# Norm 1 from a feature-major copy of x, its statistics spread by two transfers

### What does this kernel compute?

```python
def _layernorm(x, axis=-1, eps=1e-05):
    m = jnp.mean(x, axis=axis, keepdims=True)
    v = jnp.var(x, axis=axis, keepdims=True)
    return (x - m) / jnp.sqrt(v + eps)
...
    gate = jnp.einsum('bsd,hd->bsh', x, wg)
    up = jnp.einsum('bsd,hd->bsh', x, wu)
    h = jax.nn.silu(gate) * up
    return jnp.einsum('bsh,dh->bsd', h, wd)
...
    x = x + 0.5 * _L0_ffn_ref(_layernorm(x, axis=-1), L0_ffn_w_gate, L0_ffn_w_up, L0_ffn_w_down)
    x = x + _L0_attn_ref(_layernorm(x, axis=-1), L0_attn_wq_w, L0_attn_wq_b, L0_attn_wk_w, L0_attn_wk_b, L0_attn_wv_w, L0_attn_wv_b)
    x = x + 0.5 * _L0_ffn_ref(_layernorm(x, axis=-1), L0_ffn_w_gate, L0_ffn_w_up, L0_ffn_w_down)
```

### What was edited?

A second copy of x of batch 1, with features on partitions, is made on the host and loaded. The statistics of norm 1 are still made from the token-major x. GpSimd issues a transfer that stores mean and inverse deviation of a half to DRAM, and SyncE one that loads them as rows onto all partitions. VectorE subtracts and multiplies, and the high and low parts are made from the result in SBUF. The steps are reordered around it.

```diff
 PLAN = steps_of("""
-    warm 22, norm 0 0, warm 8, part 0 0, norm 0 1, part 1 0, part 0 1, part 1 1, chunk 2, chunk 3, norm 1 0, norm 1 1,
-    chunk 4, chunk 5, chunk 6, chunk 7, down 0 0, down 0 1, down 0 2, down 0 3, chunk 8, chunk 9, chunk 10, norm 2 0,
+    warm 22, norm 0 0, warm 8, part 0 0, norm 0 1, part 1 0, part 0 1, part 1 1, chunk 2, chunk 3, chunk 4, chunk 5,
+    part 6 0, part 6 1, chunk 7, down 0 0, down 0 1, down 0 2, down 0 3, chunk 8, chunk 9, chunk 10, norm 2 0,
...
     "scalar": steps_of("""
...
-    down_weight_hi 0, hidden_hi 2, norm_hi 1 0, silu 4, hidden_hi 3, norm_hi 1 1, silu 5, hidden_hi 4,
+    hidden_hi 2, turned_x_hi 0, silu 4, hidden_hi 3, down_weight_hi 0, turned_x_hi 1, silu 5, hidden_hi 4,
...
     "vector": steps_of("""
-    statistics 0 0, normalise_early 0 0, statistics 0 1, norm_lo 0 0, normalise_early 0 1, norm_lo 0 1,
-    statistics 1 0, hidden 0, statistics 1 1, hidden 1, normalise_early 1 0, normalise_early 1 1, hidden 2, hidden 3,
-    norm_lo 1 0, norm_lo 1 1, hidden 4, hidden 5, hidden 6, hidden 7, fed 0 0, fed 0 1, statistics 2 0, fed 0 2,
+    statistics 0 0, normalise_early 0 0, statistics 0 1, norm_lo 0 0, normalise_early 0 1, statistics 1 0,
+    norm_lo 0 1, statistics 1 1, hidden 0, hidden 1, hidden 2, centre 0, scale 0, hidden 3, turned_x_lo 0, centre 1,
+    scale 1, hidden 4, turned_x_lo 1, hidden 5, hidden 6, hidden 7, fed 0 0, fed 0 1, statistics 2 0, fed 0 2,
...
     "gpsimd": steps_of("""
-    inverse_std 0 0, inverse_std 0 1, inverse_std 1 0, inverse_std 1 1, hidden_lo 0, hidden_lo 1, hidden_lo 2,
+    inverse_std 0 0, inverse_std 0 1, inverse_std 1 0, spread 0, inverse_std 1 1, spread 1, hidden_lo 0, hidden_lo 1, hidden_lo 2,
...
+        x_turned_sb = rope_sb
+        stats_rows = [prob[:, 1], turned_qk[:, 1, 1]]
+        stats_dram = nc.dram_tensor("stats_dram", (2, P, HALF_TILES * 2), F32).ap()
...
+            def load_stats(wait, half):
+
+                wait(stats_stored[half], 16, 16)
+                sp.dma_start(stats_rows[half], stats_dram[half].rearrange("p f -> (p f)").partition_broadcast(P)).then_inc(stats_loaded[half], 16)
...
                 load_gate_up(2)
+                load_x(1, 1)
                 load_gate_up(3)
-                load_x(1, 1)
                 load_gate_up(4)
                 load_gate_up(5)
-                sp.dma_start(down_int, w_down).then_inc(down_loaded, 16)
+                load_x_turned()
...
+                load_stats(wait, 0)
+                if run == 0:
+                    sp.dma_start(down_int, w_down).then_inc(down_loaded, 16)
+                load_stats(wait, 1)
+                if run == 0:
+                    load_last()
+
+                wait(normed, 2 * TURNED_BY_LOAD + 2, HALF_NORMS)
+                sp.dma_start(rope_sb[:], rope).then_inc(rope_loaded, 16)
...
+                def spread(half):
+
+                    wait(rstd_ready, 2 * TURNED_BY_LOAD + half + 1, HALF_NORMS)
+                    pool.dma_start(stats_dram[half], mean_var[:, half].rearrange("p u s -> p (u s)")).then_inc(stats_stored[half], 16)
+
                 def hidden_lo(m):
-                    if m == 0:
-
-                        wait(normed, 2 * NORM_OF_STREAM[1] + 2, HALF_NORMS)
...
+                def turned_x_hi(half):
+
+                    wait(normed, 2 * TURNED_BY_LOAD + half + 1, HALF_NORMS)
+                    nc.scalar.activation(norm_tokens(xt_hi, TURNED_BY_LOAD, half), xn[:, half], ACT.Copy).then_inc(turned_x_hi_ready, 1)
...
+                def centre(half):
+
+                    wait(x_turned_loaded, 16, 16)
+                    wait(stats_loaded[half], 16, 16)
+                    wait(turned, TURNS["norm", TURNED_BY_LOAD - 1, half] + 1, len(TURNS))
+                    nc.vector.tensor_tensor(by_tile(xn[:, half]), by_tile(x_turned_sb[:, :, half * HALF_TOKENS:(half + 1) * HALF_TOKENS]),
+                                            rows_of(half, 0), ALU.subtract).then_inc(first_tile_normed, 1)
+
+                def scale(half):
+
+                    wait(first_tile_normed, 2 * TURNED_BY_LOAD + half + 1, HALF_NORMS)
+                    nc.vector.tensor_tensor(by_tile(xn[:, half]), by_tile(xn[:, half]), rows_of(half, 1), ALU.mult).then_inc(normed, 1)
+
+                def turned_x_lo(half):
+
+                    wait(turned_x_hi_ready, half + 1, 2)
+                    nc.vector.tensor_tensor(norm_tokens(xt_lo, TURNED_BY_LOAD, half), xn[:, half],
+                                            norm_tokens(xt_hi, TURNED_BY_LOAD, half).bitcast(F32), ALU.subtract).then_inc(turned_x_lo_ready, 1)
...
-                        if h < 2:
+                        if h < 2 and n == TURNED_BY_LOAD:
+                            wait(turned_x_hi_ready, halves[-1] + 1, 2)
+                        elif h < 2:
                             wait(turned_hi, TURNS["norm", n, halves[-1]] + 1, len(TURNS))
...
+    turned = x[TURNED_BY_LOAD::BATCHES].reshape(CORES, P, TILES, DC, P).transpose(0, 4, 3, 2, 1).reshape(CORES, P, DC, TOKENS)
```

More of the change, by code:

```diff
@@ L193, with build @@
 NORMALISED_BY_VECTOR = [0, 1, 3]
+TURNED_BY_LOAD = 1
 HALF_NORMS, SCORES = 2 * NORMS, BATCHES * TILES
-def build(nc, x, w_gate_up, w_down, w_qkv, b_qk, b_v, rope, out):
+def build(nc, x, x_turned, w_gate_up, w_down, w_qkv, b_qk, b_v, rope, out):
     with ExitStack() as ctx:
@@ L261, in build @@
         gate_up_loaded = [sem(f"gate_up_loaded{h}") for h in range(CHUNKS)]
-        down_loaded, const_loaded = sem("down_loaded"), sem("const_loaded")
+        x_turned_loaded = sem("x_turned_loaded")
+        stats_stored, stats_loaded = ([sem(f"stats{half}_{what}") for half in range(2)] for what in ("stored", "loaded"))
+        centred, turned_x_hi_ready, turned_x_lo_ready = sem("centred"), sem("turned_x_hi_ready"), sem("turned_x_lo_ready")
+        down_loaded, const_loaded, rope_loaded = sem("down_loaded"), sem("const_loaded"), sem("rope_loaded")
         qkv_loaded = [sem(f"qkv_loaded{w}") for w in range(3)]
@@ L285, in build @@
             sem(n) for n in ("score_ready", "max_ready", "bias_ready", "exp_ready", "inv_ready"))
-        CONSTS = 4
+        CONSTS = 3
         STORES = [(b, tiles) for b in range(BATCHES) for tiles in (
@@ L347, in load_gate_up, with load_x_turned, load_first @@
                 sp.dma_start(gate_up_int[:, h], w_gate_up[:, h]).then_inc(gate_up_loaded[h], 16)
-            def load_all():
+            def load_x_turned():
+                sp.dma_start(x_turned_sb[:], x_turned).then_inc(x_turned_loaded, 16)
+            def load_stats(wait, half):
+                wait(stats_stored[half], 16, 16)
+                sp.dma_start(stats_rows[half], stats_dram[half].rearrange("p f -> (p f)").partition_broadcast(P)).then_inc(stats_loaded[half], 16)
+            def load_first():
                 load_x(0, 0)
@@ L355, in load_all, with load_last @@
                 load_gate_up(2)
+                load_x(1, 1)
                 load_gate_up(3)
-                load_x(1, 1)
                 load_gate_up(4)
                 load_gate_up(5)
-                sp.dma_start(down_int, w_down).then_inc(down_loaded, 16)
+                load_x_turned()
+            def load_last():
                 for w in range(3):
                     sp.dma_start(qkv_raw[w], w_qkv[:, w]).then_inc(qkv_loaded[w], 16)
-                sp.dma_start(rope_sb[:], rope).then_inc(const_loaded, 16)
                 for w in (Q, K):
@@ L370, in program @@
                 if run == 0:
-                    load_all()
+                    load_first()
                 else:
@@ L414, in inverse_std @@
                     wait(spread_ready, HALF_TILES * (k + 1), HALF_TILES * HALF_NORMS)
-                    nc.gpsimd.tensor_tensor(rstd[:, half], var_eps[:, half], minus_half[:], ALU.pow).then_inc(rstd_ready, 1)
+                    inverse = mean_var[:, half, :, 1] if n == TURNED_BY_LOAD else rstd[:, half]
+                    nc.gpsimd.tensor_tensor(inverse, var_eps[:, half], minus_half[:], ALU.pow).then_inc(rstd_ready, 1)
                     if n in NORMALISED_BY_VECTOR:
@@ L450, in value_bias @@
                     last.then_inc(v_bias_added, 1)
-                does = {"qkv_weight_lo": qkv_weight_lo, "inverse_std": inverse_std, "hidden_lo": hidden_lo, "rotate": rotate, "query_lo": query_lo,
+                does = {"qkv_weight_lo": qkv_weight_lo, "inverse_std": inverse_std, "spread": spread, "hidden_lo": hidden_lo, "rotate": rotate, "query_lo": query_lo,
                         "value_bias": value_bias}
@@ L490, in normalise @@
                     wait(shift_ready, k - early + 1, HALF_NORMS - 2 * len(NORMALISED_BY_VECTOR))
-                    if n > 0:
+                    if n - 1 == TURNED_BY_LOAD:
+                        wait(turned_x_lo_ready, half + 1, 2)
+                    elif n > 0:
                         wait(turned, TURNS["norm", n - 1, half] + 1, len(TURNS))
@@ L568, in program @@
```

(19 more changed lines are left out.)

### What did one profiled run look like?

One profiled execution on the slowest core, in us unless ns is written; L12 is line 12 of the kernel. 1 busy time (PEld: TensorE's weight loads), 2 busy tenths in 40 slices (PEclk: granted clock), 3 DMA queues, 4 the chain that ended last, 5 costly groups with the idle time before them and its releaser, 6 DMA issues.

```text
span 127.9 us, 2124 instructions; the slowest of 8 cores (127.4 to 127.9 us)
## 1 busy us (share of the span) xinstructions
PE 122.9 (96%) x768; PEld 110.5 (86%) x768; DVE 85.1 (67%) x222; ACT 71.2 (56%) x133; POOL 62.4 (49%) x68
## 2 busy tenths in 40 slices
PE   4999999999999999999999999999999999999990
PEld 4999888899887899979989898888899998988990
DVE  0585976157447946999899985987879491574431
ACT  4055987999689453046525347466465824386400
POOL 2220487898797689902024794497237002006410
PEclk9999999999999999999999999999999999999998
DMA  4799992000000000000000000000000000040004
GB/s 138 128 341 241 361 281 33 0 3 0 3 0 0 5 0 0 0 0 5 0 0 0 0 0 3 5 0 0 0 0 5 0 0 0 0 164 5 0 0 164
DMA packets 3033, 6.02 MB, mean 47 GB/s; under 512 B 592, under 2 KB 848, under 8 KB 3024
## 3 DMA queue, kind: packets, MB, share of 16 engines
q1 hardware_dynamic: 3024, 5.90, 15.4%
HBM read 4.85 MB, written 1.05 MB: 46 GB/s over the span
## 4 chain that ended last, share of the span: by engine, by line
PE 93%; DVE 2%; POOL 1%; ACT 1%; issue 1%; POOLq 0%
PE gate_ps L745 26%; PE up_ps L745 23%; PE att_ps L745 22%; PE out_ps L745 9%; PE gate_ps L919 5%; PE att_ps L771 2%; PE turn_ps L900 2%; PE turn_ps L771 2%; PE turn_ps L745 1%; ACT xn L495 1%; PE up_ps L900 1%; DVE bn L605 1%; POOL rstd L415 1%; PE gate_ps L771 1%; DVE resid L714 0%
## 5 line engine op out<-in xcount | busy, mean ns | idle before, releaser
L429 POOL TENSOR_TENSOR hid_lo<-hid,hid_hi 128x512 fp32r<-128x512 f32 x21 | 27.1, 1301 | 23.8 <-ACT hid_hi L521 22.6
L415 POOL TENSOR_TENSOR rstd<-var_eps,minus_half 128x2 f32<-128x2 f32 x12 | 9.3, 776 | 30.9 <-DVE var_eps L611 30.9
L649 DVE TENSOR_TENSOR hid<-gated,up_ps 128x512 f32<-128x512 f32 x24 | 16.4, 685 | 10.9 <-ACT gated L513 8.5
L521 ACT ACTIVATE hid_hi<-hid 128x512 fp32r<-128x512 f32 x24 | 15.0, 630 | 4.9 <-DVE hid L649 4.9
L745 PE MATMUL gate_ps<-xt_hi,gate_up_hi 128*128 128x512 f32 (+1 forms) x56 | 16.1, 369 | 0.0
L745 PE MATMUL gate_ps<-xt_lo,gate_up_hi 128*128 128x512 f32 (+1 forms) x56 | 15.7, 361 | 0.0
L745 PE MATMUL up_ps<-xt_hi,gate_up_hi 128*128 128x512 f32 (+1 forms) x56 | 15.6, 360 | 0.0
L745 PE MATMUL up_ps<-xt_lo,gate_up_hi 128*128 128x512 f32 (+1 forms) x56 | 15.5, 359 | 0.0
L513 ACT ACTIVATE gated<-gate_ps 128x512 f32<-128x512 f32 x18 | 10.6, 592 | 4.0 <-PE gate_ps L745 4.0
L495 ACT ACTIVATE xn<-resid,shift,rstd 128x256 f32<-128x256 f32 x12 | 6.6, 595 | 9.6 <-POOL shift L422 9.5
L605 DVE BATCH_NORM_STATS2 bn<-resid 128x6 f32<-128x256 f32 x24 | 9.0, 417 | 4.2 <-DMA resid<-x 4.0
(11 more groups left out here) (146 smaller groups left out, 337.9 us busy)
## 6 DMA issues: line engine op xcount, KB each, us to landing
gate_up_int<-gate_up SPq DMA_DIRECT2D x6, 256.0 KB, 6.7
resid<-x SPq DMA_DIRECT2D x4, 256.0 KB, 4.9
turned_qk<-down SPq DMA_DIRECT2D x1, 768.0 KB, 9.8
cross<-qkv SPq DMA_DIRECT2D x2, 256.0 KB, 10.2
rope_sb<-rope SPq DMA_DIRECT2D x1, 512.0 KB, 10.1
out<-resid SPq DMA_DIRECT2D x1, 512.0 KB, 2.6
out<-resid SPq DMA_DIRECT2D x1, 384.0 KB, 2.7
prob<-qkv SPq DMA_DIRECT2D x1, 256.0 KB, 10.7
```

Source lines behind the costliest of these rows:

```text
L415: nc.gpsimd.tensor_tensor(rstd[:, half], var_eps[:, half], minus_half[:], ALU.pow).then_inc(rstd_ready, 1)
L429: nc.gpsimd.tensor_tensor(hid_tile(hid_lo, m), hid[:, m % 3], hid_tile(hid_hi, m).bitcast(F32), ALU.subtract).then_inc(hid_lo_ready, 1)
L521: nc.scalar.activation(hid_tile(hid_hi, m), hid[:, m % 3], ACT.Copy).then_inc(hid_hi_ready, 1)
L649: nc.vector.tensor_tensor(hid[:, m % 3], gated[:, m % 2], up_ps[m % 2][:], ALU.mult).then_inc(hid_ready, 1)
```

### How long did it take before?

| what | value |
|---|---|
| time, median of 3 runs | 130.0 us (129.92 to 130.27) |
| time of the profiled execution | 129.72 us |
| span of the slowest core in it | 127.9 us (cores 127.4 to 127.9) |
| TensorE matmul busy | 122.9 us, 96% |
| VectorE, ScalarE, GpSimd busy | 85.1, 71.2, 62.4 us |
| chain that ended last, by engine | TensorE 93%, VectorE 2%, GpSimd 1%, ScalarE 1% |

### What did the forecast say?

TensorE was taken as the bound to the end. Removing the transposes (0.87 us), less the split's small cost, gains about 0.8 us; a wait of 0.1 to 0.3 us leaves 0.6: 129.4 us, between 128.9 and 130.7.

### What happened to the run time?

The edit cost 9.4% of the run time.

The changed kernel took 142.44 us (142.02 to 142.94, 6 runs) against 130.19 us before (129.92 to 130.39, 6 runs): ratio 1.0943, 95% interval 1.0912 to 1.0974. It is 9.4% slower, where 0.6 us less was forecast.

The account below looks back on a forecast made before the run.

Parts of the forecast that it names:

- The eight transposes: Norm 1's transposes, in TensorE's chain between chunks of 1.83 us; removing them was to gain 0.87 us.
- the split of chunk 6: Chunk 6 on TensorE in halves: sixteen half-width pairs take 1.92 us where eight wide ones take 1.83 us.
- A small transfer: Store and broadcast load of norm 1's statistics: nearest row for one small unqueued transfer 1.8 us, two near 17 us.
- the second half's rows: Norm 1's second load, queued behind 768 KB of down weights, was estimated to land at 19 us.
- Subtraction, multiplication and hidden 4: VectorE's steps after the second half's rows: about 0.7 us each, hidden 4 done near 21.2 us.
- The rival: Transfers 1.5 us longer under weight loads, VectorE late, TensorE waits about 1.6 us at chunk 6: 130.8 us; slower had 0.23.

### Why was the prediction wrong?

The main cause: the statistics come to VectorE as rows too late. It stands idle 6 to 7 us for the first half's rows, and the second half's come 8 to 10 us after it could have taken them, counted along its list. Its fixed order has two hidden products behind these steps, those of chunks 3 and 4 (hidden 3 and hidden 4), which the up sides of chunks 5 and 6 need, and on the slowest core TensorE stands 9.9 us for those and then works at half clock, which costs 3.5 us more. With the wait for the rows left out, the kernel took 136.0 us in place of 142.4, but there VectorE's steps ran into GpSimd's work, which they don't in the changed kernel. With GpSimd also held back it took 133.5 to 134.4 us: so 8 to 9 of the 12.3 us lost hang on the late rows, and the other 3.3 to 4.3 us on VectorE's list, which is too long even with the rows at hand.

- **The eight transposes were to give 0.87 us and the split of chunk 6 to cost 0.1.** Nothing of this gain reached the end in any run. With no row to wait for, GpSimd held back and the multiplication left out, the kernel was level with the one before, ratio 1.0018: its chunk 6 gave 0.9 us back in waits for hidden 4 and for its own low part, which GpSimd's delayed work made longer.
- **A small transfer was priced at 1.8 us, and the second half's rows were to land at 19 us.** This is the step that failed first. The price was that of a 128 KB store at the end of the kernel, when only one other store of its core, of 384 KB, was moving. Here a store of 2 KB took 3.5 us, the first load of 256 KB 7.3 us, the second, behind the down weights, 13.3 us; the rows came at 23 and 28 to 30 us.
- **What made the loads slow** is settled only in part. With distinct rows in place of one row read 128 times the kernel took 139.97 us, with the second load ahead of the down weights 140.7 us, with both 138.0 to 139.2 us (ratio 1.068). That is 2.5 us, 1.7 us and some 3.4 us of the 12.3; why the first load of distinct rows still takes 4 to 7 us is open.
- **The store was priced at 1.8 us too.** It depends on what is queued: with the loads of rows left out, only the store waited for and the weight loads not held back, the first store took 9.9 us and landed at about 22.3 us on the slowest core, when the down weights landed too (issued at 7.33 us, landed 15.0 us later). On seven of the eight cores the two landed within 0.3 us of each other; on the eighth the store came 2.7 us later. The Trainium skill, DMA: Bandwidth & Descriptors, section "Queues, rings and completion order", says that a transfer's completion is written only after all earlier writes of that DMA engine, across its queues; these traces agree, though no run isolates it.
- **Subtraction, multiplication and hidden 4 were to take 0.7 us each.** Hidden 4 did. The other two took 1.07 us in the changed kernel, where GpSimd had nothing to do. The 0.7 came from a hidden product that reads neighbouring values. Read side by side in place of every fourth, the rows gave steps of 0.69 us, and the time, 133.5 to 134.4 us with every fourth, came to 131.4 to 132.0.
- **A term that was left out:** without the wait for rows, three of these four steps met GpSimd's low parts and took 2.0 to 2.2 us. Holding GpSimd back brought them to 1.07 us and the kernel, at 136.0 us without it, to 133.5 to 134.4. Before, the first low part waited for norm 1; the change removes that wait, and the prediction passed over it in the diff. The Trainium skill, SBUF — State Buffer, "Who interferes with whom", says that a VectorE instruction with two SBUF inputs contends with a GpSimd one that reads SBUF; the traces agree, 1.09 us against 2.18. In the changed kernel itself this cost nothing: GpSimd stood idle during the four steps on the slowest core.
- **Another:** hidden 4 was counted from the landing of the rows only. Counted along VectorE's list from hidden 2 (done at 16.8 us in the run without the wait), four steps of 1.07 us and three of 0.7 end at 23.2 us, 2 us after chunk 6 needs it, even with the rows there at once. With GpSimd held back and no row waited for, TensorE waited 2.2 us.
- **The rival**, two transfers that take 1.5 us longer and hold VectorE, named the right mechanism, but with 1.5 us in place of some 10, and without the clock: after 6 us of standing the granted clock was 0.50, which cost 3.5 us.

### What carries over to other kernels?

A chain of small transfers must be priced in the stretch where it runs, with what is queued there, and not by a store at the end of the kernel. Before work is moved from an engine that is the bound to one with a fixed list, add up that list from its last release to the step that the bound waits for: here it was 2 us too long even with free data. When a wait goes from a diff, ask which two engines it kept from working on the same memory.

### What did the runs show of the hardware?

- A VectorE step of 128 x 512 with one operand read at every fourth value takes 1.07 us, with that operand's values side by side 0.69 (both with GpSimd held back).
- With GpSimd reading SBUF at the same time, the step takes up to 2.18 us, and two low parts on GpSimd 3.38 us in place of 2.55.
- A load of one 2 KB place to 128 partitions took 5.4 to 8.7 us, of 128 distinct places 3.7 to 6.8 us (the first of two loads, over the cores of three and of two runs).
- A store of 2 KB landed after 2.7 us (median of two on the slowest core; 2.7 to 4.9 over the cores) with the weight loads held back, and after 10.5 us (7.7 to 10.5) with 1.5 MB of weights queued (768 KB of down, three of 256 KB).
- After TensorE had stood 6 us its granted clock was 0.50, and 1.00 again from 37 us on (slowest core of the changed kernel); after it had stood 2.2 us, with GpSimd held back and no row waited for, the clock was 0.50 from 26 to 28 us on the slowest core and stayed at 1.00 on two of the eight.
